# A transformer block with attention and routed experts: a closed order of score buffers, VectorE's steps reordered, and the attention writes issued by ScalarE

## The edit

The score buffer of (k, g) becomes 2 for g = 0 and k % 2 for g = 1 in every tile, in place of a round robin of three over 16 scores; TensorE waits once for each k. The waits for drained pieces of `ps_side` are reduced to the last piece of each side. VectorE copies `ps_attn` right after `c_x1hat`, ahead of the moments and the router's steps. The four DMAs that write `attn` to DRAM are issued by ScalarE, one behind each of its exps 5 to 8 of the tile (counted from 0), in place of four in a row by the sync engine; the last tile's stay there. Of the first tile's six query writes and four query loads two and one are issued by the sync engine; the second tile's query loads go to ScalarE, and the experts' weights are loaded earlier.

```diff
-        def slot(parity, k, g):
-            return (parity * G * KT + k * G + g) % SLOTS
+        def slot(k, g):
+            return 2 if g == 0 else k % 2
...
+        def write_attn(eng, w1, rows):
+            loaded_before = times(eng, plus(eng, w1, -1), 32)
+            reached(eng, ev["attn_saved"], w1)
+            reached(eng, a_loaded, loaded_before)
+            for n in rows:
+                g, h, q = n // 2, n % 2, 32 * n
+                eng.dma_start(a_scr[8 * h:8 * h + 8, :, g, :].rearrange("j m r -> m j r"), attn[q:q + hd + 1]).then_inc(a_written, 16)
...
             def prologue():
                 write_k(1)
+                write_q(sp, 1, (4, 5))
                 read_k(1, 0)
+                read_q(sp, 1, 0, (3,))
+                sp.dma_start(experts_in[:], expert_w.rearrange("e h o -> h e o")).then_inc(experts_loaded, 16)
                 write_k(2)
                 write_q(sp, 2)
                 read_k(2, 1)
-                read_q(sp, 2, 1)
...
             def tile(t, parity, before, after):
                 if before:
-                    write_attn(t)
                     read_attn(t)
...
             sp.dma_start(x_all[:, 4:T, :], x_tiles[:, 4:T, :]).then_inc(x_rest, 16)
-            sp.dma_start(experts_in[:], expert_w.rearrange("e h o -> h e o")).then_inc(experts_loaded, 16)
             tiles(sp, tile)
-            write_attn(T)
+            write_attn(sp, T, range(4))
...
# ScalarE
-                        nc.scalar.activation(probs[:, k % RING, g, :], ps_scores[:, slot(parity, k, g), :], ACT.Exp, scale=SCALE)\
+                        nc.scalar.activation(probs[:, k % RING, g, :], ps_scores[:, slot(k, g), :], ACT.Exp, scale=SCALE)\
                             .then_inc(probs_ready[k][g], 1)
+                        if before and 5 <= k * G + g < 9:
+                            write_attn(act, t, (k * G + g - 5,))
                     if k == 0 and before >= 3:
                         router(plus(act, t, -2))
+                    if k == 3 and before == 0:
+                        read_q(act, 2, 1)
...
-            write_q(act, 1)
-            read_q(act, 1, 0)
+            write_q(act, 1, (0, 1, 2, 3))
+            read_q(act, 1, 0, (0, 1, 2))
...
# TensorE
             def scores(t, t1, parity, k, exact):
+                if k:
+                    reached(pe, probs_ready[k - 1][0], t1)
+                else:
+                    reached(pe, probs_ready[KT - 1][0], t)
                 for g in range(G):
-                    if k:
-                        if g == 0:
-                            reached(pe, probs_ready[k - 1][0], t1)
-                    elif parity == 0:
-                        reached(pe, probs_ready[KT - 1][g], t)
-                    elif g == 0:
-                        reached(pe, probs_ready[KT - 1][0], t)
...
             def drained3(at, before, after, past):
+                if past < 4 <= before:
+                    reached(pe, weighted_done[1], at[-3])
+                    return
                 if past < 3 <= before:
                     reached(pe, ev["logits0_done"], at[-2])
                 if after >= 2:
                     reached(pe, ev["hT_done"], at[3])
                 if after >= 1:
                     reached(pe, ev["norm_max_done"], at[2])
-                if past < 4 <= before:
-                    reached(pe, weighted_done[1], at[-3])
...
# VectorE
+                if past < 2 <= before:
+                    c_x1hat(at[-1], parity)
+                if after >= 0 and before:
+                    c_save(t)
                 if after >= 3:
                     a_moments(at[3], at[4])
-                if past < 2 <= before:
-                    c_x1hat(at[-1], parity)
                 if past < 3 <= before:
                     c_router_top(at[-2])
-                if after >= 0 and before:
-                    c_save(t)
```

More of the change, by code:

```diff
@@ L269, in batch_of, with write_q @@
             return t // TB if isinstance(t, int) else eng.snap(t // TB, min_val=0, max_val=B - 1)
-        def write_q(eng, n1):
+        def write_q(eng, n1, copies=range(6)):
             loaded_before = times(eng, plus(eng, n1, -1), 64)
@@ L278, in write_q, with read_q @@
                 for place, a in enumerate((0, 1, 0)):
+                    if 3 * h + place not in copies:
+                        continue
                     eng.dma_start(q_scr[h, :, place].rearrange("g p r -> p g r"), rows[:, a]).then_inc(q_written, 16)
-        def read_q(eng, n1, parity):
+        def read_q(eng, n1, parity, stacks=range(4)):
             q_count, scores_before = times(eng, n1, 96), times(eng, plus(eng, n1, -2), 1)
@@ L286, in read_q @@
                 for h in range(2):
+                    if 2 * g + h not in stacks:
+                        continue
                     p0 = 64 * g + 32 * h
@@ L347, in prologue @@
                 read_k(2, 1)
-                read_q(sp, 2, 1)
[L350 to L358, removed]
             def read_attn(w1):
-                vals_before = plus(sp, w1, -1)
+                vals_before = times(sp, plus(sp, w1, -1), 1)
                 written = times(sp, w1, 64)
@@ L641, in scores @@
             def scores(t, t1, parity, k, exact):
+                if k:
+                    reached(pe, probs_ready[k - 1][0], t1)
+                else:
+                    reached(pe, probs_ready[KT - 1][0], t)
                 for g in range(G):
-                    if k:
-                        if g == 0:
-                            reached(pe, probs_ready[k - 1][0], t1)
-                    elif parity == 0:
-                        reached(pe, probs_ready[KT - 1][g], t)
-                    elif g == 0:
-                        reached(pe, probs_ready[KT - 1][0], t)
                     for h in range(2):
                         p0 = 64 * g + 32 * h
-                        out_ = ps_scores[:, slot(parity, k, g), h * HALF:(h + 1) * HALF]
+                        out_ = ps_scores[:, slot(k, g), h * HALF:(h + 1) * HALF]
                         mm = nc.tensor.matmul(out_, key_stack[p0:p0 + 32, parity, 2 * k:2 * k + 2, :].rearrange("p j r -> p (j r)"),
@@ L727, in drained0 @@
             def drained0(at, before, after, past):
-                if past < 2 <= before:
-                    reached(pe, ev["x1_done"], at[-1])
                 if after >= 1:
                     reached(pe, ev["norm_top_done"], at[2])
-                if past < 4 <= before:
+                elif past < 4 <= before:
                     reached(pe, weighted_done[2], at[-3])
+                elif past < 2 <= before:
+                    reached(pe, ev["x1_done"], at[-1])
             def side1(ps, at, batch, parity, before, after, past):
@@ L745, in drained1 @@
             def drained1(at, before, after, past):
-                if past < 2 <= before:
-                    reached(pe, ev["h2T_done"], at[-1])
                 if before >= 2 and after >= 1:
                     reached(pe, ev["values_done"], at[2])
-                if past < 4 <= before:
+                elif past < 4 <= before:
                     reached(pe, weighted_done[3], at[-3])
+                elif past < 2 <= before:
+                    reached(pe, ev["h2T_done"], at[-1])
             def side2(ps, at, batch, parity, before, after, past):
@@ L763, in drained2 @@
             def drained2(at, before, after, past):
[L765 to L768, removed]
                 if past < 3 <= before:
                     reached(pe, weighted_done[0], at[-2])
+                elif before < 2:
+                    reached(pe, ev["values_done"], at[2])
+                elif after >= 2:
+                    reached(pe, ev["qkT_done"], at[3])
             def side3(ps, at, batch, parity, before, after, past):
```

## The computation

```python
x = L0_attn_x                        # 4 x 1024 x 128, float32
mod = (silu(c) @ wmod).reshape(4, 6, 1, 128)
sa, ca, ga, sb, cb, gb = (mod[:, i] for i in range(6))
ga, gb = (sign(g) * maximum(abs(g), 0.25) for g in (ga, gb))
h = layernorm(x) * (1 + ca) + sa
# 16 heads of 8; reshape(B, H, S, 3 * 8) takes 64 consecutive rows as one head:
qkv = (h @ Wqkv.T + bqkv).reshape(B, 16, 1024, 24);  q, k, v = split(qkv, 3, -1)
vals = softmax(q @ k.T / sqrt(8)) @ v
x = x + ga * (vals.reshape(B, 1024, 128) @ Wo.T + bo)
h = layernorm(x) * (1 + cb) + sb
p = softmax(h @ router_w.T)          # 8 experts
top, idx = top_k(p, 2);  w = top / (top.sum(-1) + 1e-6)
x = x + gb * sum_j (h @ expert_w[idx_j] + p_idx_j) * w_j
```

## The kernel as it stood

| | |
|---|---|
| time, median of 3 runs | 585.24 us (583.75 to 586.53) |
| profiled execution: its time, its span | 585.24 us, 583.4 us |
| PE (TensorE) busy | 529.1 us, 91% |
| ACT (ScalarE) busy | 489.8 us, 84% |
| DVE (VectorE) busy | 347.3 us, 60% |
| POOL (GpSimd) busy | 223.4 us, 38% |
| from 200 to 280 us: PE, ACT, DVE busy | 77.98, 74.76, 51.44 us of 80 |
| the chain of waits, by line | PE ps_attn 34%, PE ps_scores 16%, PE ps_side L703 7%, ACT probs 4% |
| ACT idle before exps | 57.2 us, of it 25.9 for PE ps_scores |

### Its profile

One profiled execution on the slowest core, in us unless ns is written; L12 is line 12 of the kernel. 1 busy time (PEld: TensorE's weight loads), 2 busy tenths in 40 slices (PEclk: granted clock), 3 DMA queues, 4 the chain that ended last, 5 costly groups with the idle time before them and its releaser, 6 DMA issues.

```text
span 583.4 us, 14357 instructions
## 1 busy us (share of the span) xinstructions
PE 529.1 (91%) x4046; PEld 215.4 (37%) x4046; DVE 347.3 (60%) x1276; ACT 489.8 (84%) x546; POOL 223.4 (38%) x436
## 2 busy tenths in 40 slices
PE   7489879999999999999999999999999999999843
PEld 6233323333333333334333333433334344333222
DVE  4325356656766566666666566656676666654464
ACT  1389959999999999999999999999999999989700
POOL 1204323434444333434444333434444433333247
PEclk9999979999999999999999999999999999999977
DMA  3473332233333333332333333332333333331000
GB/s 97 104 215 90 76 89 76 67 99 83 90 84 86 90 91 90 84 81 66 92 82 90 88 87 93 88 83 68 85 83 90 85 91 90 91 85 40 22 18 13
DMA packets 85496, 48.43 MB, mean 83 GB/s; under 512 B 61508, under 2 KB 76240, under 8 KB 85456
## 3 DMA queue, kind: packets, MB, share of 16 engines
q1 hardware_dynamic: 80368, 45.60, 30.8%
q10 hardware_dynamic: 5088, 2.30, 1.5%
HBM read 32.91 MB, written 14.94 MB: 82 GB/s over the span
## 4 chain that ended last, share of the span: by engine, by line
PE 68%; DVE 15%; issue 5%; ACT 4%; SPq 3%; POOL 2%; DMA 2%; DVEq 1%; POOLq 0%
PE ps_attn L673 34%; PE ps_scores L655 16%; PE ps_side L703 7%; ACT probs L520 4%; PE ps_side L590 4%; DVE attn L982 2%; PE ps_side L682 2%; DVE weighted L1068 1%; PE ps_side L584 1%; DVE stats L997 1%; DVE x L995 1%; PE ps_side L606 1%; DVE stats L898 1%; SPq L279 1%; DVE router_p L1030 1%
## 5 line engine op out<-in xcount | busy, mean ns | idle before, releaser
L520 ACT ACTIVATE probs<-ps_scores 128x1024 f32<-128x1024 f32 x512 | 486.4, 1027 | 57.2 <-PE ps_scores L655 25.9
L673 PE MATMUL ps_attn<-probs,values 128*32 128x512 f32 x2048 | 249.0, 603 | 3.8 <-DVE attn L982 3.4
L655 PE MATMUL ps_scores<-query_stack,key_stack 32*128 32x512 f32 x1024 | 138.3, 502 | 13.6 <-ACT probs L520 9.0
L655 PEld LDWEIGHTS ps_scores<-query_stack,key_stack 32*128 32x128 f32 x1024 | 52.2, 183 | 168.8 <-ACT probs L520 146.9
L409 POOL TENSOR_SCALAR var_eps<-moments 128x1 f32<-128x1 f32 x64 | 12.3, 192 | 224.1 <-DVE moments L999 201.2
L673 PEld LDWEIGHTS ps_attn<-probs,values 128*32 128x32 f32 x2048 | 54.1, 109 | 115.9 <-issue 104.3
L703 PE MATMUL ps_side<-experts_gated,h2T 128*128 (+1 forms) x228 | 74.7, 409 | 0.0
L995 DVE TENSOR_TENSOR x<-ps_side,x_gated 128x128 f32<-128x128 f32 x30 | 8.8, 292 | 78.2 <-PE ps_side L703 76.2
L1068 DVE TENSOR_TENSOR weighted<-ps_side,coef 128x256 f32<-128x256 f32 x114 | 46.7, 410 | 3.0 <-PE ps_side L703 3.0
L988 DVE RECIPROCAL sums_inv<-sums 128x128 f32<-128x128 f32 x32 | 30.4, 951 | 23.0 <-DMA attnT<-a_scr 22.8
L444 POOL TENSOR_SCALAR coef<-expert_ids,top_idf,pair_w 128x8 f32<-128x8 f32 x32 | 13.3, 417 | 79.6 <-DVE pair_w L1047 79.6
(11 more groups left out here) (119 smaller groups left out, 508.0 us busy)
## 6 DMA issues: line engine op xcount, KB each, us to landing
key_stack<-k_scr SPq DMA_DIRECT2D x128, 128.0 KB, 2.7
query_stack<-q_scr SPq DMA_DIRECT2D x124, 64.0 KB, 2.2
q_scr<-qk_parts SPq DMA_DIRECT2D x186, 32.0 KB, 2.0
k_scr<-qk_parts SPq DMA_DIRECT2D x64, 64.0 KB, 1.7
a_scr<-attn SPq DMA_DIRECT2D x128, 18.0 KB
sums<-a_scr SPq DMA_DIRECT2D x32, 64.0 KB, 2.1
attnT<-a_scr SPq DMA_DIRECT2D x32, 64.0 KB, 2.2
out_dram<-out_all ACTq DMA_DIRECT2D x28, 64.0 KB, 1.9
```

The costliest lines, as they stand in the source:

```text
L520: nc.scalar.activation(probs[:, k % RING, g, :], ps_scores[:, slot(parity, k, g), :], ACT.Exp, scale=SCALE)\
L655: mm = nc.tensor.matmul(out_, key_stack[p0:p0 + 32, parity, 2 * k:2 * k + 2, :].rearrange("p j r -> p (j r)"), query_stack[p0:p0 + 32, par ...
L673: mm = nc.tensor.matmul(ps_attn[q:q + 32, :], values[:, parity, g, k, :], probs[:, k % RING, g, h * HALF:(h + 1) * HALF], start=(k == 0), ...
```

## Forecast, written ahead of the run

TensorE was taken as the steady bound, with ScalarE close behind. Gains of 7 us in the steady part, 3 us from the attention writes and 2 us from the first transfers sum to 12 us: 573 us, range 565 to 581.

## On the chip

The kernel now needs 3.1% less time.

| | before | after |
|---|---|---|
| time, median | 584.5 us (583.02 to 586.53, 4 runs) | 566.26 us (566.02 to 567.1, 4 runs) |
| profiled execution: its time, its span | 585.24, 583.4 us | 566.31, 564.5 us |
| PE busy | 529.1 us, 91% | 521.4 us, 92% |
| ACT busy | 489.8 us, 84% | 487.7 us, 86% |
| 200 to 280 us: PE, ACT, DVE busy | 77.98, 74.76, 51.44 us | 79.03, 76.97, 55.57 us |

The ratio is 0.9688, with a 95% interval of 0.9655 to 0.9722: 18.2 us less, where 12 were forecast.

What follows compares the result with a forecast made beforehand.

Steps and rivals of the forecast that it cites:

- TensorE as the bound, ScalarE close behind: Steady part: TensorE busy 78.0 us of each 80; ScalarE's 16 exps take 15.3 us of a tile of about 16.0.
- The buffers' price: Start of an even tile: scores take 0.89 us instead of about 0.45; closed buffers save about 0.4 us every second tile.
- The save's price: TensorE waits for VectorE's late save of the attention rows; saving a microsecond earlier removes about 0.25 us in each tile.
- The discount of the steady part: Steady gain of about 0.4 us for 28 tiles, less what TensorE and ScalarE give back to each other: 7 us.
- the fewer waits: TensorE's fewer waits, added to the buffers' and save's gains to reach about 0.4 us; no size of their own.
- The first tiles: Attention writes issued by ScalarE some 2.8 us earlier take about 3 us off TensorE's 3.8 us stall.
- The first transfers: At the kernel's start, spreading the first transfers saves some 2 us before the first exp.
- The way to the other side: Four unhidden or save-delayed issues cost ScalarE up to 1.3 us a tile; time near 600 us; slower given 0.07.

## Looking back

### Why the prediction was right in sign and mechanism, and short in size

**The outcome and its main cause.** The change took the kernel from 584.5 to 566.26 us, 18.2 us less (ratio 0.9688, 0.9655 to 0.9722); 573 us was predicted, in a range of 565 to 581, so the time came 1.3 us above the range's lower end: one term was far too small and another too large, and that the two partly cancel is luck. The main cause is that the even tiles lost 1.05 us each: they took 16.86 us from one output store to the next and take 15.81 now, the odd ones 15.77 and 15.70. From the fourth to the last save of the attention rows that makes 11.5 of the 18.9 us between the two profiled executions. Three small waits of TensorE made those 1.05 us. The round robin of three score buffers, by which the first scores of an even tile waited for the last exp of the tile before: the closed order alone brought the long tile down by 0.53 us, and the round robin put back into the changed kernel brought it up by 0.38. VectorE's late save, its copy of the attention rows behind the router's steps: copied earlier, and nothing else changed, the long tile lost 0.40 us. TensorE's waits for every piece of `ps_side` that VectorE drains: put back into the changed kernel, they cost 0.17 us. That is 0.53 + 0.40 + 0.17 = 1.10 us, about the whole. The shares depend a little on what else is in place: with the round robin kept, the rest of the change shortened the long tile from the 16.46 us of the earlier save alone to 16.19, 0.27 us.

**TensorE as the bound, ScalarE close behind: right.** After the change TensorE is busy 79.03 us of the 80 from 200 to 280 us, where it was 77.98, and ScalarE 76.97, where it was 74.76.

**The buffers' price, about 0.4 us in every second tile: right.** It was read as 0.89 us of scores against 0.45, and the runs gave 0.53 us with the closed order alone and 0.38 with the round robin put back.

**The save's price, 0.25 us in every tile: right in sum, wrong in place.** TensorE's wait for VectorE's save was read from an odd tile, where the save ended at 215.83 us and the matmuls started at 215.87. But there, as TensorE's timeline has it, the scores ahead began at 215.32 and the save held TensorE up by only 0.11 us; an odd tile gained 0.07 us. In an even tile the distance from the scores to the matmuls was 0.77 us where 0.44 is usual, and such a tile gained 0.40. The sum over a pair of tiles is 0.47 us against the 0.5 predicted.

**The discount of the steady part: the step that failed.** The prediction had 0.4 us in every second tile and 0.25 in each, which is 0.45 us a tile before anything for the fewer waits; it called the whole about 0.4 us, 11.2 us over 28 tiles. It then cut this to 7 us, on the ground that TensorE and ScalarE would give part of it back to each other. In the steady tiles nothing was given back: a pair of them gained 1.12 us, 0.56 a tile, so that also the 0.4 was small. The steady part gained 12.5 us up to the 27th save and, after a loss of 1.1 us in the last five tiles, 11.5 up to the last. The waits lay one behind another in one engine's order, on the engine that was the bound, and ScalarE had room: it was busy 93% of the stretch from 200 to 280 us, which leaves over 2 us idle in a pair of tiles. The trace of the kernel before has a pair of tiles at 32.6 us and the short one alone at 15.77, so 15.8 us was a pace that both engines already kept in every second tile; that was the evidence against a discount, and it was not used.

**The first tiles: right in kind, larger in the profile than foreseen.** The prediction had 3 us for the attention writes that no longer stand behind the query loads in the sync engine's queue, and 2 us for the first transfers. In the profiles the first four tiles gained 7.8 us. Before, TensorE stood idle for 3.80 us near 75 us, and then 16 matmuls took 3.64 us in place of 1.92, with the granted clock at 0.60 and 0.54 of full speed from 76 to 84 us. Not all of that is the stall's: in the changed kernel the 16 matmuls at the same place, near 75 us, took 2.81 us at a granted clock of 1.00. The third save of the kernel before came 5.2 us and the fourth 7.8 us later than in the changed kernel. The prediction counted the stall and not the slow clock behind it. The changed kernel with only the writes put back on the sync engine had a stall again: 1.60 us idle, 16 matmuls in 3.49 us at a clock of 0.57, the second save 2.5 us later, 569.22 us in all, 3.0 more than the changed kernel. With the writes moved alone the old kernel had no such stall, at 580.93 us against 582.45; the kernel before varied by 8 us from one execution to another, so the median gain of this part is nearer to 1.5 us than to the profile's 4.7. And the writes' place in the queue is not enough by itself: with the writes still on the sync engine, the old kernel with the closed buffer order had its stall, of 2.20 us, only near 109 us, and the one with the earlier save had none. So in the profiles, one execution each, the stall came only with the writes on the sync engine, in three kernels of four, and in none of the four with them on ScalarE; what sets its size and its place was not shown.

The Trainium skill says of such moves, on "DMA: Bandwidth & Descriptors", in the section "Issuing engines are not separate DMA queues", that starting DMAs on several engines "will only save the time on the sequencer it takes to initiate the DMA". The traces agree: a group of four attention writes took the sync engine 1.55 us of issue near 69 us, and in the steady part, where its issues filled 12.3 us of a tile of 16.3 and left it idle time, the move was worth nothing.

**The first transfers, 2 us: wrong.** The first exp came at 23.97 and not at 24.42 us, 0.45 us earlier. ScalarE's query loads were all issued by 17.58 us where it had been 20.31, but TensorE's own setup matmuls ended at 22.09 in the changed kernel and at 22.05 before, and the first scores followed them by about 1 us, where it had been 1.5. The second tile's query loads, issued by ScalarE from 30.57 us, even stand in the chain of waits for 1.5 us.

**The way to the other side, issues that hold up ScalarE: did not come.** They took 0.27 us each, while exps ran, and with the writes moved alone the tiles kept their 15.77 and 16.83 us.

What stays open: why the waits for drained pieces cost TensorE 0.18 to 0.27 us in the even tile and nothing in the odd one, which runs the same matmuls. The old order of VectorE's steps was not put back into the changed kernel, and the moved experts' load and second query loads were not tried by themselves. The medians of the parts (5.1 us for the buffers alone, 4.6 for the earlier save alone, 1.5 for the writes alone, 2.7 for the waits put back) add up to 13.8 of the 18.2 us; where the rest lies was not shown.

### What to carry to other kernels

Compare neighbouring iterations of an unrolled loop before costing a change: if one runs at 15.77 us and the next at 16.86, the quick one is a pace that all engines are known to keep, and the difference is a list of waits, found by laying the two timelines side by side. Waits that stand in a row on the engine that is the bound add up; don't discount them unless the next engine's idle time is smaller than the sum. A ring of buffers should close over one iteration, here 16 scores over three buffers, or one iteration in the cycle waits for a later reader than the others.

### What the runs showed of the hardware

A stall of TensorE was in four cases paid twice. After an idle stretch of 3.80 us (before), of 2.20 us (the closed buffer order alone), of 1.60 us (the writes put back on the sync engine) and even of 0.78 us near 511 us (the earlier save alone), the granted clock fell to between 0.54 and 0.69 of full speed over a stretch of 4 us (in the kernel before it was 0.50, the lower level of 1.2 GHz, from 77 to 83 us), and the next 16 matmuls took 3.64, 3.54, 3.49 and 3.51 us in place of 1.92. Four times the pause was different, and the loss behind it, 1.6 to 1.7 us, was the same. Idle stretches of 0.86 and 1.11 us in the first 45 us of the kernel before, and of 1.12 us near 504 us with the waits put back, were followed by no such fall, so the length of the pause alone does not tell it. The changed kernel was granted the full clock up to 520 us. Even so 16 matmuls near 75 us took it 2.81 us, and those behind the pause of 0.86 us took the kernel before 2.37, both at a granted clock of 1.00; why is open.

A DMA issue on ScalarE's queue ran while its exp was still working: the four issues in a tile, of 0.27 us each, did not lengthen the tile by what the stores could show (16.86 and 16.83 us), and the sync engine needed about 0.33 us for the same issue.
